# Second attention of a two-layer transformer: norm, projections, output product and residual moved per batch into the loop over heads

**Profiler page.** The page is one execution under the profiler, slowest core; times in us unless marked ns, Lnnn a source line. Parts: engine busy times, 40 slices in busy tenths (PEclk is TensorE's granted clock), DMA queues, the critical chain, the costliest instruction groups (busy, mean ns, idle before and its releaser), DMA issues. The chain is left out here.

```text
span 2815.4 us, 55777 instructions
## 1 busy us (share of the span) xinstructions
PE 2012.1 (71%) x16773; PEld 1498.4 (53%) x16774; DVE 1730.9 (61%) x6093; ACT 1364.9 (48%) x2560; POOL 956.0 (34%) x756
## 2 busy tenths in 40 slices
PE   0005899923876663284776777758989999999999
PEld 0002455512366663242333333447878888888888
DVE  6987777738378887774666666776423333333346
ACT  0025899933555451363666666743324434434432
POOL 4011999965058774203222222151710000000044
PEclk9998899966968776596888888978999999999999
DMA  9904877710400000059999999810246666666533
GB/s 378 413 19 162 212 209 212 219 62 5 155 1 0 0 0 4 24 184 223 302 302 304 297 301 301 250 48 4 102 149 234 232 211 239 228 216 243 219 98 113
DMA packets 249235, 483.86 MB, mean 172 GB/s; under 512 B 29105, under 2 KB 137266, under 8 KB 236082
## 3 DMA queue, kind: packets, MB, share of 16 engines
q1 hardware_dynamic: 223282, 394.54, 43.5%
q0 software_dynamic: 25856, 88.11, 10.1%
HBM read 336.26 MB, written 146.28 MB: 171 GB/s over the span
## 5 line engine op out<-in xcount | busy, mean ns | idle before, releaser
L2030 DVE SCALAR_TENSOR_TENSOR mb_full<-mb_u,mb_sg 128x512 f32<-128x512 f32 x152 | 105.0, 691 | 306.3 <-ACT mb_sg L2003 306.3
L1865 POOL DMA_INDIRECT m_y<-m_y_sorted,m_slots x64 | 64.2, 1003 | 669.4 <-issue 669.4
L869 ACT ACTIVATE a1a_prob<-a1a_neg,a1a_nmax 128x256 f32<-128x256 f32 x512 | 232.5, 505 | 4.8 <-PE a1a_tp L819 3.4
L512 PE MATMUL mb_g<-mb_xt,mb_wgu 128*128 128x256 f16 x1824 | 225.3, 274 | 8.2 <-DMA mb_wgu<-m_w_parts 5.6
L512 PE MATMUL mb_u<-mb_xt,mb_wgu 128*128 128x256 f16 x1824 | 225.2, 274 | 0.0
L802 PE MATMUL a1a_pps<-a1a_pstack,a1a_stack 64*128 64x256 f16 x512 | 112.0, 307 | 156.3 <-DVE a1a_raw L858 82.7
L869 ACT ACTIVATE a0a_prob<-a0a_neg,a0a_nmax 128x128 f32<-128x128 f32 (+1 forms) x512 | 202.2, 448 | 32.3 <-DVE a0a_nmax L928 21.2
L512 PE MATMUL mb_y<-mb_wdn,mb_act 128*128 128x256 f16 x1824 | 205.2, 273 | 0.0
L819 PE MATMUL a1a_tp<-a1a_identf,a1a_prob 128*128 128x128 f32 x1024 | 190.6, 315 | 14.4 <-ACT a1a_prob L869 13.2
L512 PEld LDWEIGHTS mb_g<-mb_xt,mb_wgu 128*128 128x128 f16 x1824 | 178.8, 98 | 29.9 <-issue 5.8
L512 PEld LDWEIGHTS mb_u<-mb_xt,mb_wgu 128*128 128x128 f16 x1824 | 179.0, 98 | 21.4
(11 more groups left out here) (383 smaller groups left out, 5168.8 us busy)
## 6 DMA issues: line engine op xcount, KB each, us to landing
mb_wgu<-m_w_parts SPq DMA_DIRECT2D x38, 2048.0 KB, 8.8
a_pos<-a1a_raw SPq DMA_DIRECT2D x256, 257.0 KB, 6.5
a1a_pos<-a_pos SPq DMA_DIRECT2D x256, 256.0 KB, 5.8
emb_ring<-in_table SPq DMA_DIRECT2D x58, 866.5 KB, 10.7
mb_wdn<-m_w_parts SPq DMA_DIRECT2D x38, 1024.0 KB, 5.7
a0a_raw<-in_m_w POOLq DMA_DIRECT2D x24, 1024.0 KB, 8.3
m_w_parts<-a0a_part POOLq DMA_DIRECT2D x24, 1024.0 KB, 5.3
m_x_sorted<-f0q_zero SPq DMA_DIRECT2D x1, 9728.0 KB, 30.5
```

The source lines that it names most:

```text
L512: last = pe.matmul(out, stationary(s, k), moving(m, k), start=j == 0, stop=j == len(pairs) - 1)
L869: last = act.activation(prob[v % 2][:, rows_of[t]], neg[v % 4][:, rows_of[t]], ACT.Exp, bias=nmax[v % 4][:, t:t + 1], scale=-1.0)
L1865: pool.indirect_dma_start(self.y[i][:, n, :], None, self.y_sorted[:, :], bass.IndirectOffsetOnAxis(ap=self.slots[:, n, i:i + 1], axis=0))\
L2030: dve.scalar_tensor_tensor(full[j % 2][:, :, :], pu[j % 2][:, :, :], 1.0 / WSCALE, sg[j % 2][:, :, :], ALU.mult, ALU.mult).then_inc(a_done, 1)
```

**Timings so far.**

- median of 3 runs: 2813.7 us (2811.78 to 2823.4)
- profiled execution: 2817.02 us, span 2815.4 us
- PE / DVE / ACT / POOL busy: 71% / 61% / 48% / 34%
- DMA queue q1 / q0: 43.5% / 10.1% of 16 engines
- second attention: 1099 to 1862 us of the span

**Task.**

```python
def _L1_attn_ref(x, ln_g, ln_b, Wq, bq, Wk, bk, Wv, bv, Wp, Wo, bo, u_bias, v_bias):
    # D = 256, H = 16 heads, dh = 16
    pe = sinusoidal_pe(S, Dm)
    xn = (x - mu) / jnp.sqrt(var + 1e-05) * ln_g + ln_b
    q = (xn @ Wq + bq).reshape(B, S, H, dh)
    k = (xn @ Wk + bk).reshape(B, S, H, dh)
    v = (xn @ Wv + bv).reshape(B, S, H, dh)
    p = (pe @ Wp).reshape(S, H, dh)
    content = jnp.einsum('bihd,bjhd->bhij', q + u_bias, k)
    pos = jnp.einsum('bihd,jhd->bhij', q + v_bias, p)
    pos = _relative_shift(pos)
    attn = jax.nn.softmax((content + pos) * scale, axis=-1)
    head = jnp.einsum('bhij,bjhd->bihd', attn, v).reshape(B, S, Dm)
    return head @ Wo + bo

h = h + _L1_attn_ref(_layernorm(h, axis=-1), L1_attn_ln_g, ...)
```

**Modification.** A new class, `Prepare1`, splits the weights of the second attention inside the blocks of the expert-lookup layer; the gain of the norm is multiplied into Wq, Wk and Wv, and the shift becomes part of the biases. The split weights go to DRAM and are loaded again when the attention begins. The two norms become one, since the second acts on a mean of nought and a variance that the first one fixes. `attention1_stage` is now a single loop over heads in which, once a batch, norm, turn, projections, splits, stores, loads, output product and residual are done between the steps of the heads. The splits are on GpSimd. All transfers are issued by the sync engine. The columns of Wq, Wk and Wp are permuted on the host, so that a stack row comes from DRAM in pieces of 2 KB. Sections of the diff (the rest of the loop over heads is as before but for names):

```diff
...
-def attention1_stage(nc, a, h, ident):
-    with ExitStack() as outer:
-        oroom = Room(nc, outer, "a1")
-        ao = oroom.sb("ao", [P, NT, C])
-        wo = [oroom.sb(f"wo{i}", [P, CK, C], FP16) for i in range(2)]
-        dram = {n: nc.dram_tensor(f"a1_{n}", [2, C, t], FP16, kind="Internal").ap()
-                for n, t in (("q", NT * P), ("qv", NT * P), ("k", NT * P), ("p", T))}
-        pos = nc.dram_tensor("a1_pos", [2 * H, T * (T + 1)], FP32, kind="Internal").ap()
-        with ExitStack() as mid:
-            vs = Room(nc, mid, "a1m").sb("vs", [P, NT, C])
...
-                split_norm_T(nc, "a1n", h, ident, *xT, affine=True, gain=a["a1_g"], shift=a["a1_b"])
-                w = {n: [room.sb(f"w{n}{i}", [P, CK, C], FP16) for i in range(2)] for n in ("q", "k", "v", "p")}
-                pe_parts = [room.sb(f"pe{i}", [P, CK, T], FP16) for i in range(2)]
-                split_weights(nc, "a1w", [(a[f"a1_w{n}"], *w[n]) for n in ("q", "k", "v", "p")]
-                              + [(a["a1_wo"], *wo), (a["a1_pe"], *pe_parts)])
...
-                project_stage(nc, "a1j", xT, [(w["q"], 0, s, bias[:, 2, :], dram["q"]),
-                                              (w["q"], 0, s, bias[:, 3, :], dram["qv"]),
-                                              (w["k"], 0, s, bias[:, 1, :], dram["k"])],
-                              (w["v"], 0), v_bias, s, vs, matmul3)
-            attend_stage(nc, "a1a", dram["q"], dram["k"], vs, ao, causal=False, pd=dram["p"], qvd=dram["qv"], posd=pos)
...
-            turn = Turn(room, [(x[0], xT[0], hi_done), (x[1], xT[1], lo_done)], ident, [2, 1])
...
-                    pool.tensor_tensor(h[:, group(n), :], h[:, group(n), :],
-                                       o_bias[:, :].unsqueeze(1).to_broadcast([P, GRP, C]), ALU.add).then_inc(biased, 1)
...
-                                      lambda out, t: matmul3(pe, out, lambda q, k: xT[q][:, k, t * P:(t + 1) * P],
...
-                        add_group(dve, h, pr, pr_ready, added, biased, n - 3, 1.0 / WSCALE)
...
+class Prepare1:
...
+    def store(self, sp):
+        sp.wait_ge(self.lo_done, len(self.names))
+        for i, n in enumerate(("q", "k", "v", "o")):
+            for q in range(2):
+                sp.dma_start(self.w_dram[i, q], self.part[n][q][:, :, :]).then_inc(self.stored, 16)
+        sp.wait_ge(self.p_split, 1)
+        for ck in range(CK):
+            sp.dma_start(self.p_dram[:, ck, :, :].rearrange("q p t -> p q t"), self.p_part[:, :, ck, :]).then_inc(self.stored, 16)
+        sp.wait_ge(self.stored, 16 * (8 + CK))
...
+    def split_hi(self, act):
+        act.wait_ge(self.scaled, 1)
+        for i, n in enumerate(self.names):
+            act.wait_ge(self.raw_in[i], 16)
+            for k in range(CK):
+                scale = self.gain[:, k:k + 1] if i < 3 else WSCALE
+                last = act.activation(self.part[n][0][:, k, :], self.raw[n][:, k, :], ACT.Copy, scale=scale)
+            last.then_inc(self.hi_done, 1)
...
+    def biases(self, dve):
+        dve.wait_ge(self.biased, 2)
+        dve.wait_ge(self.summed, 1)
+        for i, (b, at) in enumerate(((2, 0), (3, 0), (1, CK))):
+            dve.tensor_tensor(self.bias[:, i, :], self.ps_b[:, C + at:C + at + CK], self.given[:, b, :], ALU.add)
+        dve.tensor_tensor(self.v_bias[:, :], self.ps_b[:, 0:C], self.given_v[:, :], ALU.add)
...
+def attention1_stage(nc, a, h, w_dram, bias, v_bias, p_dram):
+
+    NH = B * H
+    HH, GH, R = H // 2, P // VP, 4 * DH
+    U = 2 * H
+    W = 2 * T
+    SPLIT_T, PROJECT_Q, PROJECT_K, PROJECT_V = 3, 5, 7, 9
+    STORE_Q, STORE_QV, STORE_K = 10, 11, 13
+    LOAD = 15
+    PRE = LOAD + 6
+    LEAD = PRE + 9
+    PV = LEAD + 5
+    TURN_O, PROJECT_O = 59, 61
+    LAG = 62
+    assert PV + 3 + H - 1 < TURN_O
+    dram = {n: nc.dram_tensor(f"a1_{n}", [B, 2, CK, P, T], FP16, kind="Internal").ap() for n in ("q", "qv", "k")}
...
+        part = {n: room.sb(f"part_{n}", [P, 2, CK, T], FP16) for n in ("q", "qv", "k")}
+        vs = [room.sb(f"vs{i}", [P, 2, C]) for i in range(2)]
...
+        def stack_load(engine, src_of, dst, kind, k, n):
+
+            par, slot = 1 - k // 4, 3 - k % 4
+            src = src_of(slot // 2 if kind in ("k", "p") else slot % 2)
+            engine.dma_start(dst[par * R + slot * DH:par * R + (slot + 1) * DH, :, :].rearrange("p (k j) n -> p k (j n)", k=CK),
+                             src.rearrange("k (two d j) t -> two d k (j t)", two=2, d=DH)[par]).then_inc(n, 16)
...
+            def store(n, b):
+                for ck in range(CK):
+                    sp.dma_start(dram[n][bass.ds(b, 1), :, ck, :, :].rearrange("b q p t -> p (b q) t"),
+                                 part[n][:, :, ck, :]).then_inc(stored[n], 16)
+
+            def load(n, s, u, has, lag, parts):
+
+                if has(lag) and 0 <= (u - lag) % H < 8 // parts:
+                    b = held(sp, has.per(lag, H))
+                    c = (u - lag) % U // H
+                    at = (u - lag) % H * parts
+                    if at == 0:
+                        landed, freed = held(sp, b * 32 + 32), held(sp, b * H - H)
+                        wait(sp, stored[n], landed)
+                        wait(sp, p_ready if n == "qv" else s_ready, freed)
+                    for k in range(at, at + parts):
+                        stack_load(sp, lambda q: dram[n][bass.ds(b, 1), q].rearrange("b k p t -> (b k) p t"), stacks[n][c], n, k,
+                                   loaded[n][c])
+
+            def step(s, u, has):
+                if has(PRE + 1):
+                    v = (u - PRE - 1) % U
+                    wait(sp, p_taken[v % 2], has.per(PRE + 1, 2) + 1)
+                    sp.dma_start(pos_dram[v, 0:T * (T + 1)].rearrange("(p n) -> p n", p=P),
+                                 raw[v % 4][:, :, :].rearrange("p t c -> p (t c)")).then_inc(p_out[v % 4], 16)
+                if has(PRE + 4):
+                    v = (u - PRE - 4) % U
+                    landed = held(sp, has.per(PRE + 4, 4) * 16 + 16)
+                    wait(sp, masked, s - PRE - 4 - 7)
+                    sp.wait_ge(p_out[v % 4], landed)
+                    sp.dma_start(pos[v % 8][:, :],
+                                 pos_dram[v, T:T * (T + 1)].rearrange("(p n) -> p n", p=P)).then_inc(p_in[v % 8], 16)
+                if first(u, has, STORE_Q):
+                    b = held(sp, has.per(STORE_Q, H))
+                    done = held(sp, b * 2 + 1)
+                    wait(sp, q_split, done)
+                    store("q", b)
+                if first(u, has, STORE_QV):
+                    b = held(sp, has.per(STORE_QV, H))
+                    done = held(sp, b * 2 + 2)
+                    wait(sp, q_split, done)
+                    store("qv", b)
+                if first(u, has, STORE_K):
+                    b = held(sp, has.per(STORE_K, H))
+                    done = held(sp, b + 1)
+                    wait(sp, k_split, done)
+                    store("k", b)
+                load("qv", s, u, has, LOAD, 4)
+                load("q", s, u, has, LOAD + 2, 2)
+                load("k", s, u, has, LOAD + 6, 2)
+            steps(sp, NH, LAG, step, U)
...
+                if first(u, has, 3):
+                    b = has.per(3, H)
+                    wait(pool, xn_ready, b * 2 + 2)
+                    pool.tensor_tensor(h[:, bass.ds(b * 2, 2), :], h[:, bass.ds(b * 2, 2), :],
+                                       o_bias[:, :].unsqueeze(1).to_broadcast([P, 2, C]), ALU.add).then_inc(biased, 1)
+                    if isinstance(s, int) and s == 3:
+                        blanks()
+                if first(u, has, SPLIT_T + 1):
+                    b = has.per(SPLIT_T + 1, H)
+                    wait(pool, x_taken, b + 1)
+                    wait(pool, v_summed, b)
+                    pool.tensor_tensor(xT[0][:, :, :], x_full[:, :, :], nought, ALU.add).then_inc(xh_ready, 1)
+                    wait(pool, xh_ready, b + 1)
+                    pool.tensor_tensor(xT[1][:, :, :], x_full[:, :, :], xT[0][:, :, :], ALU.subtract).then_inc(xl_ready, 1)
+                if first(u, has, PROJECT_Q + 1):
+                    b = has.per(PROJECT_Q + 1, H)
+                    wait(pool, q_taken, b + 1)
+                    for i, n in enumerate(("q", "qv")):
+                        wait(pool, stored[n], b * 32)
+                        wait(pool, k_split, b)
+                        wait(pool, q_split, b * 2 + i)
+                        pool.tensor_tensor(shifted[:, :, :], q_full[:, :, :], row_bias(i), ALU.add).then_inc(q_shifted, 1)
+                        wait(pool, q_shifted, b * 2 + i + 1)
+                        pool.tensor_tensor(part[n][:, 0, :, :], shifted[:, :, :], nought, ALU.add).then_inc(q_hi, 1)
+                        wait(pool, q_hi, b * 2 + i + 1)
+                        pool.tensor_tensor(part[n][:, 1, :, :], shifted[:, :, :], part[n][:, 0, :, :], ALU.subtract).then_inc(q_split, 1)
...
+            def turn(src):
```

(172 more changed lines are left out.)

359 lines of the change are left out of this document (358 added, 1 removed).

**After the run.** Run time went down by 2.8%.

The changed kernel takes 2738.56 us (2733.46 to 2745.08, four runs) against 2815.69 us of the kernel before: a ratio of 0.9724, 95% interval 0.9689 to 0.9759, 77 us less. The forecast was 2705 us, 110 us less, and its range reached to 2775. In the last group of experiments, beside it on the same chip, the kernel before took 2800.48 us and the changed one 2733.14 us, ratio 0.9758 (0.9735 to 0.978).

The account below looks back on a forecast made before the run. The prediction took DMA to bound the loop over heads, with idle queues in the stages around it. Its terms, 10 + 55 + 578 + 10 = 653 us against 763, gave 110 us less: 2705 us, between 2650 and 2775.

Parts of the forecast that it names:

- The main cause of the gain: Around the loop over heads: 207 us of norm, weights, projections and output product leave the path as stages of their own.
- The small terms: Outside the loop: 10 us weights' split, 55 us until the first scores, 10 us last output product.
- The weights' split: In the expert layer: the split, together with the position product, costs about 10 us there.
- The end behind the loop: After the loop over heads: the last batch's output product, about 10 us.
- The filling: Before the first scores: first batch's norm to load, about 35 us, beside some 20 us of the present filling.
- The step that failed: Loop over heads: grows from 525 to 553 us by traffic, then to 578 us by waits across engines.
- 25 us for waits across engines: Loop over heads: with three engines at 85%, waits across them cost some 25 us more, 553 to 578.
- The traffic term of 28 us: Loop over heads: 12.6 MB of stores cost 43 us, k's longer packets credited 15 us; 525 becomes 553.
- three engines at 85%: Loop over heads: engines fill up but stay below the loop's time, PE reaching about 475 us, ACT 465.
- The sum: Attention: 10 + 55 + 578 + 10 = 653 us against 763, so 110 us less.
- The way to the other side: Loop: sync-queue waits or in-order engines stretch batches beyond 42 us; loop 680 us and more, kernel about 2830; slower 0.06.

**Why the prediction was right on the gain and short on the loop.**

**The main cause of the gain was right.** Norm, weights, projections and output product had stood around the loop over heads as stages of their own, 103 + 69 + 35 = 207 us, with the DMA queues nearly idle in most of it. Done once a batch inside the loop, with the weights' split in the expert layer, they cost less than they did apart, and the attention takes 681 us instead of 763, 82 us less. Measured, the kernel went from 2815.69 to 2738.56 us. For PE and ACT this is overlap and not less work, as they are busy as long as before (2012 and 2017 us, 1365 and 1361 us). DVE also has 106 us less to do, since one norm is gone and the operands are split on POOL; how much of the gain is that and how much overlap was not tried apart. The loading of the heads' operands in 2 KB rows instead of 512 bytes, another part of the change, is no part of the gain: with 512-byte rows put back the changed kernel took 2734.12 us against 2733.14 us. The Trainium skill, "DMA: Bandwidth & Descriptors", Specifications, names 512 B as the smallest transfer for full line rate. The trace agrees: the three kinds of loads took 3.2 to 3.8 us from issue to landing (medians) with 512-byte rows and 3.1 to 3.7 us with 2 KB rows on the same chip.

**The small terms were near.** The weights' split was put at 10 us in the expert layer and took 12.6. The end behind the loop was put at 10 us and took 10 (1770 to 1780 us). The filling was put at 55 us and took 43.4.

**The step that failed is the loop.** It was forecast to grow by 53 us, from 525 to 578 us: 28 us for traffic (12.6 MB of stores less what the longer rows save) and 25 us for waits across engines. From its first scores to 1770 us it takes 615 us, 90 more. Both terms failed:

- *The traffic term of 28 us was next to nothing.* It presumed that DMA paces the loop byte for byte and would go on doing so. When half of the read-back of the position scores was left out of the changed kernel, 33.5 MB or a fifth of its traffic, the time fell by 9 us only; by that, 12.6 MB are worth 3 us, as an estimate. Even in the kernel before, the same cut brought 23 us. The DMA share of 0.96 in the changed loop misled: the queues looked full at 278 GB/s, and moved 300 GB/s as soon as the engines asked faster.
- *The waits were sized at 25 us, and one kind of them alone costs 43 us.* This is the main cause of the shortfall. PE runs its matmuls in the order of the program. The output product stood two heads behind the turn of its operand, the q projection two behind its own. ACT's copy, which came late in ACT's own queue, and POOL's two operations (1.04 and 1.15 us) for the split were through 4.4 us behind the turn, when PE had long done its two heads. PE stood still for 2.2 and 1.4 us a batch, 28.6 and 18.2 us from 1200 to 1700 us, the next head's scores behind it, and ACT and DVE ran dry. With these two jobs placed three heads behind instead, and what follows them in the batch one head later, the wait at the output product was gone, that at q was down to 6.9 us, and the kernel took 2690.46 us instead of 2733.14 (on two chips that gave the same time for the kernel before) and the loop 561 us instead of 605. The Trainium skill, "TensorE: Matmul & The Clock Gate", Step-by-step: what each phase is for, says that "The MATMULs themselves stay in program order"; the trace agrees, as the scores at 1428.25 us started only when the output product, 2.25 us late, was through.
- *A part of that comes through the clock.* For the same matmuls PE was busy 466 us in the changed loop (462 in a second execution), at a granted clock of 0.86 (0.87), and 440 us in the one without the stalls, at 0.91. So 22 to 26 of the 44 us that the loop lost show as faster matmuls.

The forecast spoke of three engines at 85%; its own sums have PE and ACT there, but DVE at 361 of 553 us, 65%. In the changed loop PE was busy 77%, ACT 73% and DVE 66% of the time.

**Some of the nearness is luck.** The sum was 653 us and came out at 681, although the loop missed by 37: the filling had been put 12 us too high. And the 28 us for traffic, which was hardly there, stood in for waits that were. Without it the loop would have been forecast at 550 us, 65 short.

**What is left of the growth** is less well known. With half of the read-back left out in both (on the same two chips), the loop over heads took 475 us in the kernel before and 551 us in the changed kernel without the stalls, 76 us more, for 87 us more of PE's busy time (355 to 442) and 77 more of ACT's (366 to 443). So added work was far from free, although PE and ACT were busy for no more than 80% of the loop. But the two loops differ in more than that work. In the one of the kernel before, ACT and DVE still waited 114 us for position writes and PE 47 us for the heads' operands, against 22 and none in the other. The kernel before loads q+u and q+v in one burst of 16 transfers a batch from POOL's queue, the changed one from the sync engine over several heads; what this part of the change was worth was not tried. So the engines' added work may well cost more than 76 us. That PE's work is one of the payers is shown: with one matmul instead of three in the four products the kernel took 2709.01 us, 24 us less. ACT's next candidate is its table loads for square root and exponential, 37 of its 77 us:

```profile
L1929 ACT ACT_TABLE_LOAD x15 | 19.2, 1283 | 0.3
...
L1893 ACT ACT_TABLE_LOAD x14 | 18.0, 1283 | 26.7 <-DVE a_var L1972 26.5
```

How the growth divides between PE, these loads, ACT's copies and DVE was not tried.

**The way to the other side** that the forecast named was a batch stretched from 33 to over 42 us, by waits in the single sync queue or by the engines that run in order. The second of these happened in part: a batch takes 615/16 = 38 us, and PE's waits for POOL are such a stretch. The first does not show: from 1200 to 1700 us the sync queue waited 1.4 us for position writes to land, where it had waited 145 us from 1310 to 1800 us in the kernel before.

**What to carry to other kernels.**

Work can be moved into a loop in which the engines wait for transfers, and pays as long as the stages it came from cost more than the loop grows. Price the growth against the engines' chain from item to item, and not against their idle share: here engines busy for 66 to 77% of the loop had little room for the added work. Place each once-a-batch job on an in-order engine behind its suppliers by the time that they need, the wait in their own queues included, and not by a count of steps: one step more at two places was worth 43 us here and cost no work. A DMA share near 1 does not prove a bound; cut the bytes and look.

**What had not been expected of the hardware.**

- The DMA share read 0.96 at 278 GB/s, in a loop that a fifth less traffic shortened by 1%, and 0.98 at 300 GB/s in the loop without the stalls: 8% more bytes a second for nearly the same share. Why is not shown.
- With that 300 GB/s, the rate of the kernel before, ACT and DVE waited 35 us for position writes from the first to the last scores, where they had waited 250 us. So it is not the rate alone that made those waits.
- The kernel before took 2815.69 us when the change was first timed and 2800.30 and 2800.48 us in the two groups of experiments, each on its own chip; the changed kernel took 2738.56 us and, in the second group, 2733.14 us. The one whose loop waits for DMA differs more; that this is the reason is not shown.
- Without the stalls of 2.2 and 1.4 us a batch PE's mean granted clock over the loop was 0.91 instead of 0.86. Not all matmuls ran faster for it: those of the q projection, right behind a stall, went from 329 to 273 ns each and those of the scores from 301 to 285 ns, while those of the k and v projections took 273 ns in both.
